# Score products over all rows of the array: zeroed copies of the keys for every head, and a new order

## The chip, the cores and the metric

The program runs on the eight cores of one Trainium2 chip. Every core does the same on its own two of sixteen sequences, and no core talks to another. The time is in device microseconds, of the slowest core.

## What is computed

Six stages follow each other on a sequence of 256 tokens with 128 channels; each normalises the rows, works, and adds to x:

```python
x = x + 0.5 * ffn0(layernorm(x))     # 8 experts of width 256, top 2 by sigmoid, relu squared
x = x + attn0(layernorm(x))          # 16 heads of 8, rotary on half of them, a null key and value
x = x + 0.5 * ffn0(layernorm(x))
x = x + 0.5 * ffn1(layernorm(x))     # 8 experts of width 512, top 2 by softmax, relu
x = x + attn1(layernorm(x))          # 16 heads of 8, a bias by distance, causal
x = x + 0.5 * ffn1(layernorm(x))
```

## The kernel before

Channels or tokens lie on the 128 partitions. A core works on two sequences, here called streams 0 and 1, each with its own buffers and four banks of PSUM. On every engine the steps of both streams, and of some preparation (splitting the expert weights, the bias curves), are interleaved by a string of digits in `TURNS`: 0 and 1 take the next step of a stream, 2 and up a step of the preparation. An engine keeps to that order; a step that has to wait holds up all behind it.

Expert layers split every operand in a rounded part and a rest, so that a product is three products of 256 columns on the fast fp32r form (L232 to L262).

An attention goes like this. Queries and keys are projected (L536). ScalarE, VectorE and GpSimd write them in three parts into staging tiles with a slot of 32 columns for each head, 24 of them used (`q_stage`, `k_stage`, L641 to L646, L505). TensorE transposes the staging into four banks (L547): two with keys, two with queries. A transposed bank holds two sets of four heads, a head on 32 rows. ScalarE copies each bank to SBUF (`kT`, `qT`, L651). The first pass then multiplies queries and keys of each head in two products (L557, L558), 16 heads by 384 columns, and VectorE takes the maxima of the rows (L760), which it places as two more columns into `q_stage` (`place_maxima`). Queries are transposed and copied again with them (L567, L655, `q2T`). The second pass (L585, L586) multiplies keys and queries on 26 rows, so that the maximum is already taken away; in the second attention a bias is added (L833 on VectorE, or L622 and L749 on ScalarE and GpSimd); ScalarE takes exponentials (L674), in the first attention GpSimd masks them (L694), and a value step multiplies four heads with their values (L529). The rest is transposes (L597, L602) and the output product (L607).

A head's products use only the rows of its slot:

```python
j, r = divmod(h, HPS)
rows, o = slice(SLOT * r, SLOT * r + KQ), s.ps[:, h % 4, :]
```

The first head waits for all four copies (`kq_copied`), a later one for the maxima of the head four before it, whose bank it uses (`s1_read`).

Of the kernel before, what the change touches and what calls it, by code (L numbers as in the profile page):

```python
# [21 lines left out]
P = 128  # L22
D = 128
T = 256
ST = T // P
E = 8
# [9 lines left out]
H = 16  # L36
HD = D // H
SLOT = 32
HPS = P // SLOT
SETS = H // HPS  # L40
# [35 lines left out]
class Link:  # L76
# [5 lines left out]
    def __call__(self, instruction):  # L82
# [5 lines left out]

TURNS = {
    "vector": (  # L90
        "004003333333330333303121000200021000331000201001111111111011010011100010010001100000000001101111111111111111"
        "100000010011100000010001000100101110011101110101100001101001000110000111101001000111000110101111001001100100"
        "110001110001100000010101101011101110011111110011101111110001100010000110001000100101001001111010010110111101"
        "111111111"),
    "scalar": (
        "002222020220200000100000130300031011131101111111011131010000013133111111000000000000000000100111011111110111"
        "111101101001000010000000100001101110111011111010111000010000010000100001010011010001100101101111011100110000"
        "111111111111110111100000000000000000000010010111111111110111111111101010000100000001000000101010001001110011"
        "10010111101111111111111111"),
    "gpsimd": (  # L100
        "001000212110000021221111100200002020022121211221111010100011100010000201020011100101001111111111000001111100"
        "1000000001010111111111"),
    "tensor": (
        "000000000000120000000000001001000001000101110111111111111011111111111111101000010000000010010011100001010011"
        "010001011000011100110001110111001111011011111011011001100100100100000001000000000100000101001011111101011111"
        "011111010111000100101011110100000000100000100000100000100100011100010111110110000100011000001011111101111011"
        "111110111001100001111111001111100111100100110001000101001011010001100110010101111001011101110011111011111101"
        "101010010100100000100000000000100100000100000010010000111000100111111101001101011000100101111011111111111111"
        "11111111111111111"),
}  # L110

# [400 lines left out]
def attn_pe(nc, pe, s, g, f, n, b):  # L512
# [47 lines left out]
    for half in range(2):  # L560
        yield
# [49 lines left out]
def attn_act(nc, act, s, g, f, n, b):  # L611
# [244 lines left out]

FIRST = dict(ident=P, neg_half=ST, eps=ST, gate0=E, expert_bias=E, lower=E * E, pick=E)


def instances():
# [7 lines left out]
def program(nc, a, out):  # L870

    ctx = ExitStack()
    with ctx:
# [13 lines left out]
        for name, columns in FIRST.items():  # L887
# [1 line left out]
            at += columns  # L889
        g = group(ident=view["ident"], ident_r=sb("ident_r", [P, P], fp32r),  # L890
                  pick=sb("pick", [WR, E], fp32r), lower=view["lower"],
                  neg_half=view["neg_half"], eps=view["eps"], load_tables=load_tables, const_ready=const_ready, curve_step=curve_step, curves_stored=curves_stored)


        def split_matrices(name, blocks, stack):
# [31 lines left out]
        def stream(number):  # L927
# [5 lines left out]
            def fb(name, shape, dt=fp32, stack=ctx):  # L933
                return sb(own(name), shape, dt, stack)
# [35 lines left out]
            w.kT = fb("kT", [P, SETS, T], fp32r)  # L970
            w.v = fb("v", [P, ST, H, SLOT])
            w.junk, w.top, w.probs = fb("junk", [P, NJ, HC], bf16), fb("top", [P, ST, H]), fb("probs", [P, NPR, 2, HC])
            w.den, w.rden = fb("den", [P, ST, H]), fb("rden", [P, ST, H])

            with ExitStack() as stack:
                w.turned, w.geo_cos = (fb(x, [P, ST, 2 * H, HD // 2], fp32, stack) for x in ("turned", "geo_cos"))
                w.null_qk, w.null_s = fb("null_qk", [P, ST, D], fp32, stack), fb("null_s", [P, ST * H], fp32, stack)
                w.null_d, w.null_p = fb("null_d", [P, ST * H], fp32, stack), fb("null_p", [P, ST * H], fp32, stack)
                w.nulls, w.num = fb("nulls", [P, ST, H, HD], fp32, stack), fb("num", [P, ST, H, HD], fp32, stack)
            w.biased = fb("biased_scores", [P, NB, HC])  # L980

# [168 lines left out]
def layouts(i):  # L1150
# [4 lines left out]
    def rows(v):  # L1155
        return c(np.broadcast_to(v.reshape(1, -1), (P, v.size)))
# [12 lines left out]
    for n in range(NPARTS):  # L1169
# [13 lines left out]
    lower = np.tril(np.ones((P, P), np.float32))  # L1183
    first = dict(ident=eye, neg_half=np.full((P, ST), -0.5, np.float32), eps=np.full((P, ST), LN_EPS, np.float32),
                 gate0=i["L0_ffn_gate_w"].T, expert_bias=rows(i["L0_ffn_expert_bias"]),
                 lower=rows(np.tril(np.ones((E, E), np.float32), -1)), pick=pick)
# [32 lines left out]
```

## Time and profile before

| | us |
|---|---|
| three runs | 299.15, 301.04, 301.15 (median 301.04) |
| the profiled execution | 300.01, its span 298.3 on the slowest core (3), the others from 294.0 |
| busy on core 3 | TensorE 260.2, VectorE 217.7, ScalarE 195.8, GpSimd 146.0 |

Read it so: the span is from the first to the last instruction of a core, and the time has 1.7 us around it. TensorE is the busiest engine, but the busy share is a mean over stages that differ; the stages of core 3 are expert layers to about 50 us, the first attention of both streams to about 102, expert layers to 194, the second attention to 245, and the last expert layer.

### The profile page before, as it was taken

Reading aid. Unit: us, or ns where it says so; the run is one execution under the profiler, and the core shown is the slowest. Engines: PE = TensorE matmul, PEld = TensorE weight load, DVE = VectorE, ACT = ScalarE, POOL = GpSimd, SP = SyncE. Lnnn points to the kernel's source line nnn. Section 1 sums busy time; section 2 is a strip of 40 time slices with the busy share of each in tenths; the row PEclk is TensorE's granted clock in tenths of the full one; section 3 lists DMA queues with packets and bytes.
Section 4 is the critical chain, followed back from the end, with each engine's and each line's share of the span. In section 5 each row is a group of like instructions: output and inputs, shape, how many; then the busy total and the mean of one; then the engine's idle time right before and its main releaser. Section 6 shows DMA issues by size and latency. Waiting matters only on the chain.

```text
span 298.3 us, 5924 instructions; the slowest of 8 cores (294.0 to 298.3 us)
## 1 busy us (share of the span) xinstructions
PE 260.2 (87%) x1992; PEld 224.7 (75%) x1992; DVE 217.7 (73%) x776; ACT 195.8 (66%) x397; POOL 146.0 (49%) x186
## 2 busy tenths in 40 slices
PE   2399697898887789899999999879899699999995
PEld 1299596486554588799999999638566488999995
DVE  3799976499715579768889678867975549888672
ACT  2588887756566286768678677237658537689572
POOL 1033178724899142333657885253405306556752
PEclk9999998555588699989999999955555559999999
DMA  6989970000000000000899960000000000000000
GB/s 60 262 204 250 331 131 5 1 1 2 1 2 0 2 0 1 2 0 3 114 126 128 127 74 2 0 0 3 0 0 3 1 0 2 1 2 1 2 19 20
DMA packets 15711, 14.06 MB, mean 47 GB/s; under 512 B 1520, under 2 KB 13632, under 8 KB 15680
## 3 DMA queue, kind: packets, MB, share of 16 engines
q1 hardware_dynamic: 15680, 13.68, 25.9%
q8 instruction: 16, 0.26, 0.4%
q14 instruction: 15, 0.12, 0.1%
HBM read 12.36 MB, written 1.31 MB: 46 GB/s over the span
## 4 chain that ended last, share of the span: by engine, by line
PE 58%; DVE 10%; SPq 9%; POOL 9%; DMA 6%; ACT 4%; issue 3%; DVEq 0%; POOLq 0%; ACTq 0%
PE s_banks L232 6%; PE s_banks L262 6%; DMA curves_dram<-s_curves 6%; PE s_banks L256 6%; PE s_banks L234 5%; PE s_banks L233 5%; PE s_banks L257 5%; PE s_banks L529 5%; SPq L1005 5%; PE s_banks L585 3%; PE s_banks L536 2%; POOL s_probs L694 2%; PE s_banks L547 2%; DVE s_junk L760 2%; PE s_banks L557 2%
## 5 line engine op out<-in xcount | busy, mean ns | idle before, releaser
L363 POOL TENSOR_TENSOR s_h_lo<-s_h,s_h_hi 128x512 fp32r<-128x512 f32 x56 | 75.8, 1362 | 81.2 <-ACT s_h L345 77.7
L340 ACT ACTIVATE s_h_hi<-s_scaled 128x512 fp32r<-128x512 f32 x96 | 59.7, 630 | 21.3 <-DVE s_scaled L391 12.7
L391 DVE SCALAR_TENSOR_TENSOR s_scaled<-s_banks,b,s_wb 128x256 f32<-128x256 f32 x128 | 54.1, 476 | 12.1 <-PE s_banks L234 11.3
L232 PE MATMUL s_banks<-s_x_hi,ffn_up_hi 128*128 128x256 f32 x192 | 58.4, 304 | 5.1 <-DVE ffn_up_lo L1020 4.3
L233 PE MATMUL s_banks<-s_x_lo,ffn_up_hi 128*128 128x256 f32 x192 | 55.7, 290 | 0.0
L234 PE MATMUL s_banks<-s_x_hi,ffn_up_lo 128*128 128x256 f32 x192 | 55.5, 289 | 0.0
L256 PE MATMUL s_banks<-s_h_hi,ffn_down_hi 128*128 128x256 f32 x192 | 51.0, 288 | 0.0
L257 PE MATMUL s_banks<-s_h_hi,ffn_down_lo 128*128 128x256 f32 x192 | 49.9, 282 | 0.0
L345 ACT ACTIVATE s_h<-s_scaled 128x512 f32<-128x512 f32 x76 | 47.3, 622 | 0.0
L232 PEld LDWEIGHTS s_banks<-s_x_hi,ffn_up_hi 128*128 128x128 f32 x192 | 38.2, 199 | 7.2 <-issue 5.1
L262 PE MATMUL s_banks<-s_h_lo,ffn_down_hi 128*128 128x256 f32 x192 | 39.0, 286 | 1.7 <-DVE s_h_lo L401 1.7
L233 PEld LDWEIGHTS s_banks<-s_x_lo,ffn_up_hi 128*128 128x128 f32 x192 | 38.4, 200 | 0.1
L234 PEld LDWEIGHTS s_banks<-s_x_hi,ffn_up_lo 128*128 128x128 f32 x192 | 38.2, 199 | 0.0
L256 PEld LDWEIGHTS s_banks<-s_h_hi,ffn_down_hi 128*128 128x128 f32 x192 | 36.4, 190 | 0.4
L257 PEld LDWEIGHTS s_banks<-s_h_hi,ffn_down_lo 128*128 128x128 f32 x192 | 36.5, 190 | 0.1
L262 PEld LDWEIGHTS s_banks<-s_h_lo,ffn_down_hi 128*128 128x128 f32 x192 | 29.5, 190 | 2.4 <-DVE s_h_lo L401 2.2
L386 DVE SCALAR_TENSOR_TENSOR s_scaled<-s_banks,s_wb 128x512 f32<-128x512 f32 x32 | 21.5, 684 | 5.8 <-PE s_banks L234 4.1
L529 PE MATMUL s_banks<-s_probs,s_v 128*32 128x256 f32 (+1 forms) x256 | 22.6, 498 | 2.4 <-POOL s_probs L694 2.2
L311 ACT COPY s_wb<-s_banks 128x512 f32<-128x512 f32 x32 | 18.6, 582 | 8.0 <-PE s_banks L242 7.7
L760 DVE CUSTOM_DVE_ANT_0 s_junk<-s_banks,mask 128x128 bf16<-128x128 f32 x64 | 18.6, 353 | 4.6 <-PE s_banks L558 4.6
L585 PE MATMUL s_banks<-s_q2T,s_kT 26*128 26x256 f32 x64 | 19.5, 521 | 2.2 <-ACT s_oT L616 1.9
L674 ACT ACTIVATE s_probs<-s_biased_scores 128x384 f32<-128x384 f32 x32 | 15.9, 522 | 6.4 <-DVE s_biased_scores L834 4.0
(159 smaller groups left out, 517.1 us busy)
## 6 DMA issues: line engine op xcount, KB each, us to landing
ffn_up_raw<-in_up SPq DMA_DIRECT2D x4, 512.0 KB, 11.8
ffn_down_raw<-in_down SPq DMA_DIRECT2D x4, 512.0 KB, 12.4
table_k<-curves_dram SPq DMA_DIRECT2D x16, 128.0 KB, 7.7
table_q<-curves_dram SPq DMA_DIRECT2D x16, 128.0 KB, 9.6
ffn_up_raw<-in_up SPq DMA_DIRECT2D x4, 256.0 KB, 8.3
ffn_down_raw<-in_down SPq DMA_DIRECT2D x4, 256.0 KB, 8.5
curves_dram<-s_curves SPq DMA_DIRECT2D x4, 256.0 KB, 14.2
wqkv<-in_wqkv SPq DMA_DIRECT2D x2, 192.0 KB, 3.4
```

Source lines behind the costliest of these rows:

```text
L232: mm(u, f.up_hi[:, k, :], m.x_hi[:, :], start=True, stop=False)
L233: mm(u, f.up_hi[:, k, :], m.x_lo[:, :], start=False, stop=False)
L234: last = mm(u, f.up_lo[:, k, :], m.x_hi[:, :], start=False, stop=True)
L256: mm(y, f.down_hi[:, k, :], h, start=k == 0, stop=False)
L257: mm(y, f.down_lo[:, k, :], h, start=False, stop=False)
L262: q = mm(y, f.down_hi[:, k, :], h, start=False, stop=last and i == 1 and f.b2 is None)
L340: nc.scalar.activation(m.h_hi[:, j % NH, :], m.scaled[:, j % NS, :], rounded).then_inc(s.hi_full, 1)
L345: nc.scalar.activation(m.h[:, j % NH, :], m.scaled[:, j % NS, :], rounded).then_inc(s.h_full, 1)
L363: nc.gpsimd.tensor_tensor(m.h_lo[:, j % NH, :], m.h[:, j % NH, :], m.h_hi[:, j % NH, :].bitcast(fp32), ALU.subtract).then_inc(s.lo_pool, 1)
L391: i = v.scalar_tensor_tensor(out=m.scaled[:, j % NS, k * T:(k + 1) * T], in0=s.ps[:, j % NU, k * T:(k + 1) * T], scalar=f.b1[:, 2 * j + k: ...
L529: i = mm(o, w.v[:, t, h, :], w.probs[:, h // 2 % NPR, h % 2, lo:hi], start=t == 0, stop=t == 1)
L585: mm(o[:, 0:T], w.kT[rows, j, 0:P], w.q2T[rows, j, 0:T], start=True, stop=True)
```

## The change

A head's products run over all 128 rows. `kT` becomes four times as large, 16 heads by 256: for each of the four places r in a set ScalarE copies a whole bank of keys with a scale per row (`quarters`, a new constant of 128 by 4) that is one on the 32 rows of place r and zero elsewhere. That is four copies for a bank of keys, eight in all, and one for a bank of queries, in place of four in all. Queries stay as they were, four heads on 128 rows, so the rows of the other heads meet zeros. Head 0 waits for five copies, head 1 for nine and head 3 for all ten; the first copy waits until both banks of keys are transposed. `kT` takes the memory of `k_stage`, the probabilities that of `q_stage` and `junk`; `den` and `rden` share with the tile of biased scores.

The order is new on all engines. In it, in the first attention:

- TensorE does heads 0 to 3 of stream 0, then stream 1's projection (as before), but stream 1's key transposes come after head 9 of stream 0 (before: after head 11).
- VectorE does heads 0 to 4 of stream 0 ahead of stream 1's rotary step (before: 0 to 2).
- GpSimd has done five splits of expert weights more when it clears the stages of stream 1 (before: three), and two more than before when it masks the first probabilities.

And in the second attention:

- ScalarE's copies for stream 0 lie between stream 1's expert steps 9 and 13 (before: between 9 and 10, all in a row); for stream 1 nine of ten come before the first exponentials of stream 0.
- TensorE does the first five heads of stream 0's second pass ahead of stream 1's head 0 (before: two).

```diff
-    for bank in range(4):
-        yield
-        act.wait_ge(s.kq_psum, 4 * b + bank + 1)
-        to = (w.kT if bank < 2 else w.qT)[:, bank % 2 * 2:bank % 2 * 2 + 2, :]
-        nc.scalar.copy(to, s.ps[:, bank, :].rearrange("p (j t) -> p j t", t=T)).then_inc(s.kq_copied, 1)
+    for bank in range(2):
+        sets = slice(2 * bank, 2 * bank + 2)
+        keys, queries = (s.ps[:, x, :].rearrange("p (j t) -> p j t", t=T) for x in (bank, 2 + bank))
+        for r in range(HPS):
+            yield
+            if bank == r == 0:
+                act.wait_ge(s.kq_psum, 4 * b + 2)
+            own_rows = w.kT[:, :, :].rearrange("p (j r) t -> p r j t", r=HPS)[:, r, sets, :]
+            nc.scalar.activation(own_rows, keys, ACT.Copy, scale=g.quarters[:, r:r + 1]).then_inc(s.kq_copied, 1)
+        yield
+        act.wait_ge(s.kq_psum, 4 * b + 2 + bank + 1)
+        nc.scalar.copy(w.qT[:, sets, :], queries).then_inc(s.kq_copied, 1)
...
+BANK_COPIES = 2 * (HPS + 1)
+COPIES_BEFORE = {0: HPS + 1, 1: BANK_COPIES - 1, 3: BANK_COPIES}
...
-        if h == 0:
-            pe.wait_ge(s.kq_copied, 4 * b + 4)
+        if h in COPIES_BEFORE:
+            pe.wait_ge(s.kq_copied, BANK_COPIES * b + COPIES_BEFORE[h])
...
-        j, r = divmod(h, HPS)
-        rows, o = slice(SLOT * r, SLOT * r + KQ), s.ps[:, h % 4, :]
-        mm(o[:, 0:P], w.qT[rows, j, 0:P], w.kT[rows, j, 0:P], start=True, stop=True)
-        mm(o[:, P:HC], w.qT[rows, j, P:T], w.kT[rows, j, 0:T], start=True, stop=True).then_inc(s.s1_full, 1)
+        q, o = w.qT[:, h // HPS, :], s.ps[:, h % 4, :]
+        mm(o[:, 0:P], q[:, 0:P], w.kT[:, h, 0:P], start=True, stop=True)
+        mm(o[:, P:HC], q[:, P:T], w.kT[:, h, 0:T], start=True, stop=True).then_inc(s.s1_full, 1)
...
-        j, r = divmod(h, HPS)
-        rows, o = slice(SLOT * r, SLOT * r + KQ + 2), s.ps[:, BANK[h], :]
-        mm(o[:, 0:T], w.kT[rows, j, 0:P], w.q2T[rows, j, 0:T], start=True, stop=True)
-        mm(o[:, T:HC], w.kT[rows, j, P:T], w.q2T[rows, j, P:T], start=True, stop=True).then_inc(s.s2_full, 1)
+        q, o = w.q2T[:, h // HPS, :], s.ps[:, BANK[h], :]
+        mm(o[:, 0:T], w.kT[:, h, 0:P], q[:, 0:T], start=True, stop=True)
+        mm(o[:, T:HC], w.kT[:, h, P:T], q[:, P:T], start=True, stop=True).then_inc(s.s2_full, 1)
...
-            w.q_stage, w.k_stage = fb("q_stage", [P, ST, H, SLOT], fp32r), fb("k_stage", [P, ST, H, SLOT], fp32r)
+            with ExitStack() as stack:
+                w.k_stage = fb("k_stage", [P, ST, H, SLOT], fp32r, stack)
+            w.kT = fb("kT", [P, H, T], fp32r)
+            with ExitStack() as stack:
+                w.q_stage = fb("q_stage", [P, ST, H, SLOT], fp32r, stack)
+                w.junk = fb("junk", [P, NJ, HC], bf16, stack)
+            w.probs = fb("probs", [P, NPR, 2, HC])
...
+                 quarters=np.repeat(np.eye(HPS, dtype=np.float32), SLOT, axis=0))
```

## Rows read from the trace of the kernel before

**Rows 1.** Stretches: busy us (instructions) of PE, PEld, DVE, ACT, POOL; PEclk, DMA, GB/s

```profile
50.60:84.80 34.20, 30.16 (x216) 21.75 (x218) 24.52 (x153) 21.09 (x45) 20.82 (x37) 0.50 0.01 2
84.80:95.00 10.20, 7.71 (x92) 5.26 (x84) 4.67 (x12) 7.61 (x20) 10.20 (x18) 1.00 0.00 0
...
101.80:194.00 92.20, 87.38 (x699) 82.73 (x697) 74.15 (x223) 63.70 (x128) 47.28 (x46) 0.98 0.42 47
194.00:217.90 23.90, 20.42 (x130) 14.58 (x130) 18.77 (x110) 14.31 (x32) 9.40 (x19) 0.50 0.00 1
217.90:245.20 27.30, 24.54 (x181) 16.65 (x178) 14.05 (x60) 15.05 (x33) 6.58 (x12) 0.50 0.00 1
```

**Rows 2.** Chain that ended last, in order of time: start, us, engine and line

```profile
51.26 0.73 PE s_banks L547 x4
...
81.14 0.16 PE s_banks L586 x2
...
84.21 1.23 POOL ffn_up_lo L1020
...
98.13 1.51 PE s_banks L529 x16
...
178.44 1.32 PE s_banks L547 x16
...
195.45 2.94 PE s_banks L536 x4
...
201.09 2.24 PE s_banks L547 x16
...
218.02 0.68 PE s_banks L567 x4
...
243.85 0.87 PE s_banks L597 x4
```

**Rows 3.** Table of rows 1, for stretches in which one engine is full

```profile
71.00:98.00 27.00, 22.03 (x219) 14.54 (x218) 14.76 (x71) 16.87 (x42) 25.23 (x45) 0.69 0.00 1
126.00:129.00 3.00, 3.00 (x15) 3.00 (x15) 2.36 (x10) 1.88 (x5) 1.14 (x1) 0.50 0.00 0
130.00:135.00 5.00, 5.00 (x45) 5.00 (x45) 3.97 (x12) 3.94 (x9) 1.29 (x1) 1.00 0.00 0
82.00:84.50 2.50, 2.50 (x28) 1.62 (x24) 0.12 (x2) 1.22 (x4) 2.29 (x4) 0.50 0.03 7
205.00:210.00 5.00, 5.00 (x45) 3.67 (x45) 5.00 (x29) 4.45 (x10) 3.14 (x6) 0.50 0.01 3
204.50:220.10 15.60, 14.19 (x113) 9.93 (x112) 15.29 (x90) 10.06 (x22) 5.69 (x10) 0.50 0.00 1
```

**Rows 4.** Timeline of TensorE: start, us, line, what

```profile
54.17 0.49 PE L557 MATMUL s_banks<-s_kT,s_qT 24*128 24x128 f32 x4 [0.23 <-ACT s_qT L651]
54.44 0.54 PE L558 MATMUL s_banks<-s_kT,s_qT 24*128 24x256 f32 x4
...
61.53 0.47 PE L557 MATMUL s_banks<-s_kT,s_qT 24*128 24x128 f32 x1
...
62.09 0.47 PE L557 MATMUL s_banks<-s_kT,s_qT 24*128 24x128 f32 x1
...
88.18 0.86 PE L529 MATMUL s_banks<-s_probs,s_v 128*32 128x256 f32 x16 [0.59 <-POOL s_probs L694]
```

**Rows 5.** Groups of instructions by line and form: busy us, mean ns

```profile
L622 ACT COPY s_biased_scores<-s_banks 128x384 f32<-128x384 f32 x10 | 4.7, 472 | 1.6 <-PE s_banks L586 1.6
...
L631 ACT ACTIVATE s_qkv<-s_banks,s_rstd 128x384 f32<-128x384 f32 x4 | 2.2, 572 | 2.0 <-PE s_banks L536 2.0
```

**Rows 6.** Timeline of ScalarE

```profile
52.01 1.09 ACT L651 CAST s_kT<-s_banks 128x512 fp32r<-128x512 f32 x2 [0.86 <-PE s_banks L547]
```

**Rows 7.** Timeline of VectorE

```profile
55.04 0.29 DVE L760 CUSTOM_DVE_ANT_0 s_junk<-s_banks,mask 128x128 bf16<-128x128 f32 x1 [2.46 <-PE s_banks L558]
...
58.49 0.43 DVE L787 TENSOR_TENSOR s_geo_cos<-s_qkv,cos 128x256 f32<-128x256 f32 x1 [1.69 <-ACT s_qkv L631]
```

More of the change, by code:

```diff
@@ L90 @@
     "vector": (
-        "004003333333330333303121000200021000331000201001111111111011010011100010010001100000000001101111111111111111"
-        "100000010011100000010001000100101110011101110101100001101001000110000111101001000111000110101111001001100100"
-        "110001110001100000010101101011101110011111110011101111110001100010000110001000100101001001111010010110111101"
+        "004003333333333033330132100020003100012000201001111111111101010011100000110100100000000001101111111111111111"
+        "100000010011100000010001000100101110011101110110010010100101001010001001110010010110100110101111100111000110"
@@ L94 @@
+        "000011100010010000001011110100101111011100111111011100111010001100010001101000100110001100011001010111111110"
         "111111111"),
     "scalar": (
-        "002222020220200000100000130300031011131101111111011131010000013133111111000000000000000000100111011111110111"
-        "111101101001000010000000100001101110111011111010111000010000010000100001010011010001100101101111011100110000"
-        "111111111111110111100000000000000000000010010111111111110111111111101010000100000001000000101010001001110011"
@@ L99 @@
-        "10010111101111111111111111"),
+        "002222020220200010000000130300011033110111111111011131003100000000010331111111111111000000000000000000010101"
+        "111101111111111101101001000010000000100001101110111011110110111000010000010000001010001000111000001111011110"
+        "111100110001000100101101111111110111010111110010000000000000000000101111110111111111111101100110100010000001"
+        "00001000010100101010000110111111110111111111111111"),
     "gpsimd": (
-        "001000212110000021221111100200002020022121211221111010100011100010000201020011100101001111111111000001111100"
@@ L102 @@
-        "1000000001010111111111"),
+        "001000212110000022122211111000002002002222112111101110100011100010000202001011000010111111111111000001110110"
+        "0010000001010111111111"),
     "tensor": (
-        "000000000000120000000000001001000001000101110111111111111011111111111111101000010000000010010011100001010011"
-        "010001011000011100110001110111001111011011111011011001100100100100000001000000000100000101001011111101011111"
-        "011111010111000100101011110100000000100000100000100000100100011100010111110110000100011000001011111101111011"
@@ L107 @@
-        "111110111001100001111111001111100111100100110001000101001011010001100110010101111001011101110011111011111101"
-        "101010010100100000100000000000100100000100000010010000111000100111111101001101011000100101111011111111111111"
+        "000000000000120010000000000001000001100001111110011111111111111111111111011000010000001000000111001010100110"
+        "001010010001010010111000111010111011111110111011010110100100100001001000000000000001000101000111111011011111"
+        "111011011011101000110001110010000000001010000000000011001000101011000011110100011001000011001011111101110111"
@@ L109 @@
+        "110111111111011110110001110111001001101001100001000000100111011000110010110011110001101110101101110111111110"
+        "010101010001100001000100000000100100000010000010010001101010001010000001111011111111100001111111111110111111"
         "11111111111111111"),
@@ L855, in whole @@
     return {2: lambda: t[:, :], 3: lambda: t[:, :, :], 4: lambda: t[:, :, :, :]}[len(t.shape)]()
-FIRST = dict(ident=P, neg_half=ST, eps=ST, gate0=E, expert_bias=E, lower=E * E, pick=E)
+FIRST = dict(ident=P, neg_half=ST, eps=ST, gate0=E, expert_bias=E, lower=E * E, pick=E, quarters=HPS)
 def instances():
@@ L891, in program @@
                   pick=sb("pick", [WR, E], fp32r), lower=view["lower"],
-                  neg_half=view["neg_half"], eps=view["eps"], load_tables=load_tables, const_ready=const_ready, curve_step=curve_step, curves_stored=curves_stored)
+                  quarters=view["quarters"], neg_half=view["neg_half"], eps=view["eps"], load_tables=load_tables, const_ready=const_ready, curve_step=curve_step, curves_stored=curves_stored)
         def split_matrices(name, blocks, stack):
@@ L969, in stream @@
             w.oT = fb("oT", [P, SETS, T])
-            w.kT = fb("kT", [P, SETS, T], fp32r)
             w.v = fb("v", [P, ST, H, SLOT])
-            w.junk, w.top, w.probs = fb("junk", [P, NJ, HC], bf16), fb("top", [P, ST, H]), fb("probs", [P, NPR, 2, HC])
-            w.den, w.rden = fb("den", [P, ST, H]), fb("rden", [P, ST, H])
+            w.top = fb("top", [P, ST, H])
             with ExitStack() as stack:
@@ L978, in stream @@
                 w.null_d, w.null_p = fb("null_d", [P, ST * H], fp32, stack), fb("null_p", [P, ST * H], fp32, stack)
+                w.den, w.rden = fb("den", [P, ST, H], fp32, stack), fb("rden", [P, ST, H], fp32, stack)
                 w.nulls, w.num = fb("nulls", [P, ST, H, HD], fp32, stack), fb("num", [P, ST, H, HD], fp32, stack)
@@ L1185, in layouts @@
                  gate0=i["L0_ffn_gate_w"].T, expert_bias=rows(i["L0_ffn_expert_bias"]),
-                 lower=rows(np.tril(np.ones((E, E), np.float32), -1)), pick=pick)
+                 lower=rows(np.tril(np.ones((E, E), np.float32), -1)), pick=pick,
+                 quarters=np.repeat(np.eye(HPS, dtype=np.float32), SLOT, axis=0))
     return dict(
```

## Prediction

> **What bounds the kernel now.** I read a table of busy time and clock by stretches first, then the chain that ended last inside the attention stretches, then stretches in which one engine is full, then single products.
>
> The table splits the run in two kinds of work [rows 1]. From 101.8 to 194.0 us, most of the expert layers, TensorE is busy 87.4 of 92.2 us at a granted clock of 0.98, so at 2.4 GHz. In attention (50.6 to 84.8 and 194.0 to 245.2) the clock is 0.50, that is 1.2 GHz, for 85.4 us. TensorE is still busy for 30.2 of 34.2 us and for 45.0 of 51.2 us, but with products of half speed.
>
> The chain says that this half speed is paid for. From 51.26 to 81.3 us TensorE has 47 of its pieces, 19.8 us in sum; from 195.45 to 244.7 it has 65, 34.6 us ([rows 2] has the first and the last piece of each). Of these the score products of both passes are 10.3 and 10.0 us, the rest transposes, projections and value products. Between 82 and 98 us the chain is mostly on GpSimd, which is busy 25.2 of the 27.0 us after 71 [rows 3].
>
> What the clock follows, in the rows [rows 3]: from 205 to 210 us TensorE has no idle time, most of its work is score products on 24 or 26 rows, and the clock stays at 0.50. From 126 to 129 it does expert products on 128 rows, as busy and also at 0.50, and from 130 on the clock is 1.00. From 82.0 to 84.5 it does value products and transposes on 128 rows with few score products between, and the next stretch has 1.00 [rows 1]. I take from this that score products on 128 rows would raise the clock as expert products do. That is an inference from three stretches, not a measurement of such a product.
>
> **The change, part by part.**
>
> *Products.* Score products use row groups of the array, a head each. Four heads together start at 54.17 us and end at 54.98, 0.81 us; heads that come alone follow each other in 0.56 us (61.53, 62.09) [rows 4]. So a head costs 0.20 us in a group and 0.56 alone. After the change four heads can't run side by side. No row has a 128-row score product; the nearest are expert products of 256 columns, 15 in 3.00 us = 0.20 each at half clock [rows 3], and transposes of 128 columns, 16 in 2.24 us = 0.14 each [rows 2]: 0.35 us a head at half clock, with what lies between. At full clock it is 5.00 us by 45 = 0.11, and 1.32 by 16 = 0.08: 0.20 us with the same. So a head costs between 0.15 more and 0.21 less at half clock, and between nothing and 0.36 less at full clock.
>
> The Trainium skill, "TensorE: Matmul & The Clock Gate", Part 3, speaks against the change: small products in separate row groups run at the same time, with 3.07 times the speed measured for four. By that rule alone the change loses, which is the first rival below. The trace agrees: four heads take 0.81 us, where single ones follow in 0.56.
>
> *ScalarE.* Four copies of 128x512 per attention become ten: eight of keys with a per-row scale, two of queries. Two plain ones take 1.09 us together, 0.55 each [rows 6]. The scaled form isn't in the trace; 128x384 takes 572 ns with a per-row scale and 472 without [rows 5], so the scale adds between nothing (if it overlaps) and 0.10 us. Eight at 0.55 to 0.65 and two at 0.55 are 5.5 to 6.3 us instead of 2.2: 3.3 to 4.1 us more per attention, 13 to 16 on four. ScalarE has 29.4 us busy in the 51.2 us of the second attention [rows 1], so there is room; what counts is the wait.
>
> *The new wait, first attention.* Head 0 waits for five copies, head 1 for nine, head 3 for ten. Both key banks must be transposed first: 51.26 plus 0.73 for one, plus four by 0.14 for the other, 52.5 us [rows 2]. Nine copies are made at 57.5 to 58.3 and ten at 58.0 to 58.8. VectorE takes heads 0 and 1 together, so its maxima start at about 58.3 instead of 55.04 us, 3.3 later [rows 7]. Behind head 3 TensorE's queue holds the other stream's projection, which goes from 54.9 to about 59; behind it wait that stream's rotary step on VectorE and its key transposes, and these stand ahead of heads 10 to 15 of the first stream. VectorE's own idle time (1.69 us before 58.49) swallows part. I count the first stream's maxima to end 1.1 us later if the projection runs at full clock and 3.4 if not, and take +2.5. GpSimd, the bound from 71 us on, gets its first probabilities that much later, but the new order does two splits of expert weights (1.23 us each [rows 2]) ahead of them, -2.5, so its floor moves by 0. After 98 us come a value step, 1.51 us at half clock [rows 2] and 0.86 at full [rows 4], and six expert products on the chain: -0.65 and six by 0.08, -1.1. With 0.4 for transposes before the second pass the first attention gives -1.5 us.
>
> *Second attention.* For the stream that goes first the copies fall among the other's expert products, where ScalarE has 63.7 us busy in 92.2 and TensorE is nearly full [rows 1]; three more microseconds in ten fill it: +1. The other stream's projection (2.94 us) and transposes (2.24) are on the chain [rows 2]; at full clock I take half, -1.5, and -0.9. But its copies, and the first stream's first exponentials, which now stand behind nine of them in ScalarE's queue, cost +2.5. About 0 so far. From 204.5 to 220.1 us VectorE is busy 15.3 of 15.6 [rows 3]: there a faster TensorE gives nothing. From 218.02 to 244.7 the chain has 20.7 us of TensorE (32 of the 65 pieces, six of them value steps). At full clock 43% less, as for the value step (0.86 to 1.51): -8.9 at most. Then the exponentials and the biases of the last stream come last (ScalarE 15.1, VectorE 14.1 us of 27.3 [rows 1]), so I take -6.5.
>
> *Memory.* Keys now lie over the staging of keys, probabilities over that of queries. Each is written after the transposes that read the staging, which are ahead of it on the same path, so I count 0. If that cover were gone it would be GpSimd's clearing of the stages that waits; it comes after the stream's previous stage has ended, as before.
>
> *Sum.* -1.5 + 1 + 0 - 6.5 = -7 us. The profiled execution took 300.0 us (span 298.3 and 1.7 around it), so 293. The median of the runs is 301.0, 0.3% more; on its footing I say 294. With all waits on copies hidden (-6) and the whole 8.9 us gained (-2.4) it is 285.5.
>
> **The rivals.**
> 1. *The clock does not rise*, since zeroed rows count for nothing, or since the waits keep TensorE too sparse: the change doesn't do what it is meant to do. About 100 of the 128 heads run at half clock and are 20.3 us of the chain now, 0.20 each, the grouped price; at 0.35 they cost 35, +15 us. It decides from the point where TensorE at 1.2 GHz is the bound: 64 heads by 0.35 us, with value products and transposes, fill an attention. Where VectorE is full a third of it is hidden: +10, and the waits +2, so 312. For it: three of four rows hold zeros, and no row tells rows used from data moved. Against it: 205 to 210 beside 126 to 129 us [rows 3].
> 2. *The clock rises only in parts*, as the first passes, paced by VectorE's maxima, leave TensorE idle. The last passes gain, and the waits on copies take it back: +2.5, +1 and +2.5 against -6. 299 to 303, no change.
> 3. *All is realised*: 54.4 us of TensorE on the chain (19.8 and 34.6) shrink by 43%, -23, so 277. VectorE's and GpSimd's full stretches [rows 3] speak against more than two thirds.
>
> **How the numbers follow.** Forecast (285 to 298): 0.56. Rival 1 (304 to 316): 0.21. Rival 2: 0.19. Rival 3 (below 285): 0.04. One per cent of 301 is 3.0 us, about what a measurement of this kernel can tell from no change: faster is the forecast and rival 3, 0.60; same is rival 2, 0.19; slower is rival 1, 0.21. The range that holds 8 in 10 reaches a little into rival 3, to 282, and into rival 1, to 311. Faster alone has 285 to 298.
>
> **What would show it.** The clock of the stretches from 58 to 84 and 200 to 245 us: near 1.00 if I am right, 0.50 for rival 1, mixed for rival 2. A value step on the chain of 0.86 us instead of 1.51. A score head of 0.35 us at half and 0.20 at full clock, one after the other. Scaled copies 0.55 to 0.65 us apart, VectorE's first maximum some 3 us after where it is now, ScalarE's busy time 13 to 16 us up. GpSimd full from 71 to 98 as before. I am wrong if the clock follows the data and not the rows, or if TensorE stands behind ScalarE's copies at more places than the two named.

## The result and the profile after

The changed kernel takes 310.1 us (median) where the kernel before takes 300.1 beside it: a ratio of 1.033, 95% interval 1.018 to 1.047. It is slower by 10 us, though the interval leaves open whether by more than 2%; I had said 294, faster. Ratios, here and below, leave out runs that were disturbed on one die; medians don't, which matters in one table below (e7: 309.0 with two such runs, 306 without).

The profiled execution took 311.5 us, its slowest core (1) a span of 309.8. That core has a trouble of its own: a weight load landed late and TensorE's clock fell to 0.50 at 35 us. So I read core 7, which at 306.2 us is in the middle of the eight, and of the kernel before the same core 7 (span 296.6).

The first view is the table of stretches of core 7 after, in the columns of [rows 1]: stream 0's key transposes to its maxima, the rest of the first attention, the first expert products behind it, the expert layers, and the two halves of the second attention.

```profile
50.20:72.80 22.60, 16.52 (x78) 13.56 (x79) 13.48 (x82) 17.13 (x32) 11.12 (x16) 0.58 0.00 1
72.80:110.30 37.50, 31.30 (x285) 25.51 (x285) 19.60 (x101) 21.60 (x52) 23.23 (x43) 0.86 0.01 2
110.30:125.00 14.70, 13.27 (x78) 12.83 (x78) 9.82 (x21) 9.33 (x20) 5.21 (x5) 0.71 0.00 1
125.00:205.80 80.80, 75.14 (x605) 71.25 (x603) 65.04 (x201) 56.93 (x112) 42.47 (x45) 1.00 0.49 53
205.80:231.70 25.90, 22.12 (x147) 17.60 (x148) 19.61 (x106) 17.93 (x39) 8.08 (x15) 0.74 0.00 1
231.70:258.50 26.80, 22.65 (x200) 17.62 (x199) 18.96 (x72) 18.72 (x41) 8.89 (x14) 0.87 0.01 2
```

The clock did rise. On core 7, from stream 0's key transposes to stream 1's output product, it was 0.60 in the kernel before (52.3 to 105.9 us) and is 0.76 (50.2 to 110.1); in the second attention, from stream 1's projection, it was 0.57 and is 0.80. The median of the cores goes from 0.85 to 0.90. But TensorE's idle time rises with it, from 7.0 to 12.3 us and from 6.1 to 7.9 us in these two stretches, and the expert products from 110 to 125 us, at 0.71 here, are at 1.00 in the same place of the kernel before.

Where the ten microseconds are lost, from the start times of the same steps on core 7 (us; the last five kernels are experiments below):

| kernel | first attention ends (output product, stream 1) | second: projection, stream 0 | projection, stream 1 | second ends (output product, stream 1) | span |
|---|---|---|---|---|---|
| before | 105.9 | 173.0 | 194.6 | 246.3 | 296.6 |
| after | 110.1 | 181.9 | 205.8 | 257.8 | 306.2 |
| all rows alone (e6) | 107.8 | 174.9 | 195.9 | 244.1 | 294.3 |
| idle copies alone (e9) | 109.8 | 176.9 | 200.7 | 255.3 | 305.6 |
| ten copies, own rows, old order (e5) | 110.5 | 177.6 | 203.7 | 260.2 | 310.5 |
| new order alone (e2) | 117.8 | 186.6 | 212.3 | 271.3 | 319.8 |
| new order, all rows, four copies (e7) | 107.2 | 174.8 | 199.2 | 253.2 | 301.6 |

After against before: +4.2 by the end of the first attention (whose key transposes start 2.1 us earlier in the new order, at 50.2 us), +4.7 more in the expert layers, +2.3 between the two projections, and the second attention then takes 51.9 us where it took 51.8. It gives nothing back; the last expert layer is 1.9 us shorter (48.4 for 50.3). Core 7 isn't the mean in this: over the eight cores the same steps are +5.1, +2.0, +2.3, +2.3 and -1.8 us, so on most of them the second attention is longer than before.

The chain that ended last, of core 7 after, answers to the first part of [rows 2]:

```profile
50.22 1.10 PE s_banks L552 x8
51.34 2.43 ACT s_kT L659 x4
53.77 0.47 ACT s_qT L662
54.24 1.24 ACT s_kT L659 x3
55.83 0.75 ACT s_kT L659
...
65.24 1.24 PE s_banks L552 x8
66.51 2.43 ACT s_kT L659 x4
68.94 0.48 ACT s_qT L662
69.41 2.34 ACT s_kT L659 x4
71.79 0.47 PE s_banks L561
```

ScalarE's key copies stand on the chain of both streams, 9.2 us from 50 to 72. For stream 0 that was foreseen. For stream 1 it wasn't: TensorE has the other stream's heads 1 and 2 in its queue ahead of stream 0's maximum transposes, and at 71.79 it has waited for stream 1's copies.

The timeline of ScalarE answers to [rows 6], that of VectorE to [rows 7]:

```profile
51.34 2.43 ACT L659 ACTIVATE s_kT<-s_banks,first 128x512 fp32r<-128x512 f32 x4 [0.39 <-PE s_banks L552]
53.64 0.60 ACT L662 CAST s_qT<-s_banks 128x512 fp32r<-128x512 f32 x1
54.10 2.47 ACT L659 ACTIVATE s_kT<-s_banks,first 128x512 fp32r<-128x512 f32 x4
```

```profile
57.46 0.29 DVE L771 CUSTOM_DVE_ANT_0 s_junk<-s_banks,mask 128x128 bf16<-128x128 f32 x1 [2.85 <-PE s_banks L562]
```

The four scaled copies take 2.30 us up to the start of the next (51.34 to 53.64), 0.57 each; two plain ones of the kernel before take 1.0 (54.05 to 55.04, shown below at e9), 0.50 each. So a scaled copy costs some 0.07 us more. The first maximum comes 7.2 us after the transposes' start; on core 7 before it was 3.8.

The timeline of TensorE answers to [rows 4]: heads behind each other, here of a first pass at half clock and of a second pass at full clock.

```profile
57.22 0.31 PE L561 MATMUL s_banks<-s_kT,s_qT 128*128 128x128 f32 x1
...
57.65 0.31 PE L561 MATMUL s_banks<-s_kT,s_qT 128*128 128x128 f32 x1
...
89.06 0.35 PE L588 MATMUL s_banks<-s_q2T,s_kT 128*128 128x256 f32 x1
...
89.31 0.33 PE L588 MATMUL s_banks<-s_q2T,s_kT 128*128 128x256 f32 x1
```

A head follows the next in 0.43 us at half clock (57.22, 57.65) and 0.25 at full (89.06, 89.31; down to 0.22 at 77.75). In the kernel before, four side by side at half clock are 0.81 us, 0.20 each. Both clocks occur in both passes: of the 64 heads of the first passes on core 7, 26 still ran at half clock (their second product takes 0.52 us, at full clock 0.33).

### The profile page after: what moved, and what is told of

It is laid out like the page before. It is cut to its first block, busy times and chain, and to the rows that moved or that the text cites. A ratio compares the mean times of both kernels' runs of the same rounds, so it can differ in the third digit from the quotient of the medians.

```text
span 309.8 us, 5948 instructions; the slowest of 8 cores (302.6 to 309.8 us)
## 1 busy us (share of the span) xinstructions
PE 263.5 (85%) x1992; PEld 236.5 (76%) x1992; DVE 218.4 (71%) x776; ACT 209.6 (68%) x421; POOL 145.6 (47%) x186
## 4 chain that ended last, share of the span: by engine, by line
PE 59%; ACT 11%; DVE 10%; POOL 5%; SPq 5%; issue 5%; DMA 4%; DVEq 0%; POOLq 0%; ACTq 0%
PE s_banks L237 7%; PE s_banks L267 6%; PE s_banks L239 6%; PE s_banks L238 6%; PE s_banks L261 6%; PE s_banks L262 6%; ACT s_kT L659 4%; DMA ffn_down_raw<-in_down 4%; PE s_banks L534 3%; PE s_banks L588 3%; PE s_banks L247 3%; PE s_banks L541 3%; DVE s_junk L771 2%; SPq L1021 2%; PE s_banks L562 2%
## 5 line engine op out<-in xcount | busy, mean ns | idle before, releaser
L368 POOL TENSOR_TENSOR s_h_lo<-s_h,s_h_hi 128x512 fp32r<-128x512 f32 x56 | 74.8, 1342 | 84.6 <-ACT s_h L350 77.1
L237 PE MATMUL s_banks<-s_x_hi,ffn_up_hi 128*128 128x256 f32 x192 | 60.1, 313 | 5.8 <-DVE ffn_up_lo L1036 4.1
L238 PE MATMUL s_banks<-s_x_lo,ffn_up_hi 128*128 128x256 f32 x192 | 57.0, 297 | 0.0
L239 PE MATMUL s_banks<-s_x_hi,ffn_up_lo 128*128 128x256 f32 x192 | 56.8, 296 | 0.0
L262 PE MATMUL s_banks<-s_h_hi,ffn_down_lo 128*128 128x256 f32 x192 | 50.2, 283 | 0.0
L237 PEld LDWEIGHTS s_banks<-s_x_hi,ffn_up_hi 128*128 128x128 f32 x192 | 39.7, 207 | 7.8 <-issue 4.7
L267 PE MATMUL s_banks<-s_h_lo,ffn_down_hi 128*128 128x256 f32 x192 | 39.4, 289 | 1.4 <-DVE s_h_lo L406 1.1
L238 PEld LDWEIGHTS s_banks<-s_x_lo,ffn_up_hi 128*128 128x128 f32 x192 | 39.8, 208 | 0.4 <-issue 0.3
L239 PEld LDWEIGHTS s_banks<-s_x_hi,ffn_up_lo 128*128 128x128 f32 x192 | 39.5, 206 | 0.0
L267 PEld LDWEIGHTS s_banks<-s_h_lo,ffn_down_hi 128*128 128x128 f32 x192 | 29.8, 192 | 2.1 <-DVE s_h_lo L406 1.5
L561 PE MATMUL s_banks<-s_kT,s_qT 128*128 128x128 f32 x64 | 20.9, 327 | 5.8 <-ACT s_kT L659 2.9
L588 PE MATMUL s_banks<-s_q2T,s_kT 128*128 128x256 f32 x64 | 22.7, 398 | 3.0 <-ACT s_oT L619 2.1
L562 PE MATMUL s_banks<-s_kT,s_qT 128*128 128x256 f32 x64 | 24.3, 410 | 0.0
## 6 DMA issues: line engine op xcount, KB each, us to landing
table_q<-curves_dram SPq DMA_DIRECT2D x16, 128.0 KB, 10.4
curves_dram<-s_curves SPq DMA_DIRECT2D x4, 256.0 KB, 13.8
```

The costliest lines, as they stand in the source:

```text
L237: mm(u, f.up_hi[:, k, :], m.x_hi[:, :], start=True, stop=False)
L238: mm(u, f.up_hi[:, k, :], m.x_lo[:, :], start=False, stop=False)
L239: last = mm(u, f.up_lo[:, k, :], m.x_hi[:, :], start=False, stop=True)
L262: mm(y, f.down_lo[:, k, :], h, start=False, stop=False)
L267: q = mm(y, f.down_hi[:, k, :], h, start=False, stop=last and i == 1 and f.b2 is None)
L368: nc.gpsimd.tensor_tensor(m.h_lo[:, j % NH, :], m.h[:, j % NH, :], m.h_hi[:, j % NH, :].bitcast(fp32), ALU.subtract).then_inc(s.lo_pool, 1)
```

## The experiments

The change has three parts that can be set one by one: the rows of the products, the six more copies with their waits, and the order. Eight kernels are all their combinations, each against the kernel before on its own chip:

| order | copies | rows | us | ratio, 95% interval | clock |
|---|---|---|---|---|---|
| old | 4 | own | 300 (before) | 1 | 0.85 |
| old | 4 | all (e6) | 301.2 | 1.0035, 0.9998 to 1.0073 | 0.92 |
| old | 10 | own (e5) | 318.0 | 1.0573, 1.0519 to 1.0628 | 0.84 |
| old | 10 | all (e3) | 316.1 | 1.0575, 1.0507 to 1.0642 | 0.90 |
| new | 4 | own (e2) | 323.1 | 1.0784, 1.0727 to 1.0841 | 0.82 |
| new | 4 | all (e7) | 309.0 | 1.0175, 1.0092 to 1.0258 | 0.92 |
| new | 10 | own (e1) | 324.2 | 1.0845, 1.0763 to 1.0926 | 0.82 |
| new | 10 | all (after) | 310.1 | 1.0329, 1.0183 to 1.0474 | 0.90 |

The clock is the median of the cores in the profiled execution.

### Own rows, in the changed kernel (e1)

```diff
-        q, o = w.qT[:, h // HPS, :], s.ps[:, h % 4, :]
-        mm(o[:, 0:P], q[:, 0:P], w.kT[:, h, 0:P], start=True, stop=True)
+        j, r = divmod(h, HPS)
+        rows, o = slice(SLOT * r, SLOT * r + KQ), s.ps[:, h % 4, :]
+        mm(o[:, 0:P], w.qT[rows, j, 0:P], w.kT[rows, h, 0:P], start=True, stop=True)
...
```

> The changed kernel with its ten copies, its waits and its order, but each score product over its own 24 or 26 rows again. Theory W (the copies, the waits and the order cost some 20 us and the raised clock gives some 10 back): the clock falls to about 0.85 and the kernel is slower than the changed one, 313 to 322 us. Rival P (the full-row products themselves are what costs, each 0.23 to 0.43 us on its own instead of four side by side): faster than the changed one, 297 to 304 us.

324.2 us, clock 0.82. Full rows are worth 15 us (1.0845 to 1.0329) where everything else has been changed. Theory W holds, 2 us beyond its numbers.

### The order alone (e2)

The four strings of the changed kernel in the kernel before, the ten copy digits of ScalarE's folded into four. One line of TensorE's:

```diff
-        "000000000000120000000000001001000001000101110111111111111011111111111111101000010000000010010011100001010011"
+        "000000000000120010000000000001000001100001111110011111111111111111111111011000010000001000000111001010100110"
```

> The kernel before, its program untouched, in the changed kernel's order of steps (the ten copy steps folded into the four that it has). If the order alone carries the loss: 306 to 312 us with the clock still about 0.85. If the copies and waits carry it: 298 to 302 us.

323.1 us, more than either number: the order costs 23 us in the kernel it wasn't made for. The groups of the score products on core 7, 50 to 120 us, first of the kernel before and then of this one:

```profile
L585 PE MATMUL s_banks<-s_q2T,s_kT 26*128 26x256 f32 x32 | 9.0, 488 | 0.5 <-ACT s_probs L674 0.3 <-ACT s_oT L616 0.2
L558 PE MATMUL s_banks<-s_kT,s_qT 24*128 24x256 f32 x32 | 8.2, 518 | 0.0
L557 PE MATMUL s_banks<-s_kT,s_qT 24*128 24x128 f32 x32 | 7.3, 456 | 1.3 <-DVE s_top L760 0.9 <-ACT s_qT L651 0.2
L586 PE MATMUL s_banks<-s_q2T,s_kT 26*128 26x128 f32 x32 | 5.5, 277 | 0.0
```

```profile
L585 PE MATMUL s_banks<-s_q2T,s_kT 26*128 26x256 f32 x32 | 12.5, 566 | 3.1 <-ACT s_oT L616 2.1 <-ACT s_probs L674 0.8
L558 PE MATMUL s_banks<-s_kT,s_qT 24*128 24x256 f32 x32 | 9.5, 506 | 0.0
L557 PE MATMUL s_banks<-s_kT,s_qT 24*128 24x128 f32 x32 | 8.7, 451 | 3.3 <-DVE s_top L760 2.4 <-ACT s_qT L651 0.9
L586 PE MATMUL s_banks<-s_q2T,s_kT 26*128 26x128 f32 x32 | 7.0, 304 | 0.0
```

The products of both passes, 32 heads each, have 7.7 us more of busy time (37.7 against 30.0 in sum; within a group time side by side counts once), and its idle time ahead of them is 4.6 us longer (6.4 against 1.8). The new order sets products of the two streams and other steps between each other, so fewer lie next to one with which they can run side by side: 14 heads of the first pass and 16 of the second stand alone in the timeline, before 8 and 8. That this makes the whole 7.7 us isn't shown, as the clock of the stretch is lower too (0.56, before 0.68).

### The change in the old order (e3)

The four strings of the kernel before in the changed kernel, ScalarE's copy digits repeated so that they are ten. The same line:

```diff
-        "000000000000120010000000000001000001100001111110011111111111111111111111011000010000001000000111001010100110"
+        "000000000000120000000000001001000001000101110111111111111011111111111111101000010000000010010011100001010011"
...
```

> The change (full-row products, ten copies, shared memory) in the order of the kernel before, the ten copies in place of the four. If the order carries the loss: 291 to 298 us, what was predicted. If the copies and waits carry it: 306 to 314 us, no better than the changed kernel; the granted clock about 0.90 either way.

316.1 us. With all of the change in place the new order saves 7 us (1.0575 to 1.0329). So the order isn't what loses, though alone it costs most.

### No zeros (e4)

```diff
-                 quarters=np.repeat(np.eye(HPS, dtype=np.float32), SLOT, axis=0))
+                 quarters=np.ones((P, HPS), np.float32))
```

> The changed kernel with ones in place of the zeros of the quarter table, so that no row of the copied keys is zero (the scores then mix four heads: that part of the result is changed). If the clock goes by rows in use, as the theory of the change has it: granted clock as in the changed kernel, 0.90 to 0.93, and 306 to 312 us. If it goes by the data that move: in the score stretches the clock differs, and the mean with it by over 0.02.

One run, 310.5 us, clocks of the cores 0.900 to 0.910. In this run the clock didn't depend on whether the rows of the keys hold zeros.

### Ten copies, own rows, old order (e5)

The kernel of e3 with the edit of e1.

> Ten copies with their waits and the shared memory, in the order of the kernel before, each product over its own 24 or 26 rows: what the copies alone cost in that order. Theory C (copies and waits cost about 30 us there and the full rows give 14 back, as they gave from 324 to 310 us in the new order): 326 to 333 us. Rival F (in the old order the full rows give nothing or cost, and the copies cost some 5 to 16 us): 304 to 316 us.

318.0 us: neither number. Copies and waits, at the places where the repeated digits put them, cost 17 us, and the full rows give nothing back (1.0573 and 1.0575). The timeline of TensorE on core 7 in the second attention shows who stands behind the waits:

```profile
184.91 0.28 PE L262 MATMUL s_banks<-s_h_hi,ffn_down_lo 128*128 128x256 f32 x1
185.99 0.32 PE L562 MATMUL s_banks<-s_kT,s_qT 24*128 24x128 f32 x1 [0.81 <-ACT s_qT L664]
...
188.32 0.32 PE L562 MATMUL s_banks<-s_kT,s_qT 24*128 24x128 f32 x1 [1.83 <-ACT s_kT L661]
...
188.74 0.61 PE L267 MATMUL s_banks<-s_h_lo,ffn_down_hi 128*128 128x256 f32 x2
189.14 0.41 PE L237 MATMUL s_banks<-s_x_hi,ffn_up_hi 128*128 128x256 f32 x1
```

Heads 0 and 1 of stream 0 wait 0.81 and 1.83 us, and the other stream's expert products (L267, L237), which need neither, stand behind them; when they go on it is at half clock (0.21 us from one to the next at 189.14 and 189.35, 0.12 before the wait).

### All rows alone (e6)

```diff
-        j, r = divmod(h, HPS)
-        rows, o = slice(SLOT * r, SLOT * r + KQ), s.ps[:, h % 4, :]
+        j, rows, o = h // HPS, slice(0, P), s.ps[:, h % 4, :]
...
```

> The kernel before with nothing changed but the rows of its score products: all 128 of the four copied sets, so that each score mixes four heads (that part of the result is changed). Theory C (full rows give about 14 us wherever the copies are not late): 284 to 291 us at a granted clock over 0.90. Rival F (the products lose side by side what the clock gives): 297 to 306 us.

301.2 us, as before, at a clock of 0.92. The forecast's gain isn't there even where no copy is added. On core 7 the second attention gains (48.1 us from stream 1's projection to its output product, before 51.8) and the first doesn't. Three other cores (3, 5, 6), at 298.5 to 299.3 us, set the time. Core 5 first, then core 7, in the columns of [rows 1]:

```profile
95.00:100.00 5.00, 2.76 (x36) 1.50 (x36) 2.72 (x9) 1.12 (x4) 3.48 (x9) 0.79 0.00 0
100.00:105.00 5.00, 4.33 (x23) 3.98 (x20) 2.33 (x10) 1.54 (x3) 0.00 (x0) 0.50 0.01 3
105.00:110.00 5.00, 3.88 (x20) 3.68 (x20) 3.10 (x9) 3.06 (x6) 0.78 (x1) 0.68 0.00 0
110.00:115.00 5.00, 4.18 (x23) 4.19 (x24) 3.94 (x7) 2.97 (x6) 2.26 (x4) 0.66 0.00 0
```

```profile
95.00:100.00 5.00, 2.85 (x31) 2.10 (x30) 2.86 (x5) 2.50 (x6) 4.92 (x11) 1.00 0.00 0
100.00:105.00 5.00, 3.80 (x31) 2.95 (x32) 2.54 (x11) 1.38 (x4) 1.15 (x3) 0.66 0.01 3
105.00:110.00 5.00, 3.43 (x26) 2.82 (x24) 3.78 (x12) 3.28 (x7) 0.00 (x0) 1.00 0.00 0
110.00:115.00 5.00, 4.59 (x38) 4.57 (x39) 3.82 (x8) 4.13 (x10) 3.48 (x4) 1.00 0.00 0
```

From 95 to 100 us TensorE is busy for 2.8 of 5 us (before: 3.5 on core 5, 4.05 on core 7): it has caught up with GpSimd's masks and waits, as in this line of core 7:

```profile
101.20 1.51 PE L529 MATMUL s_banks<-s_probs,s_v 128*32 128x256 f32 x16 [2.25 <-POOL s_probs L692]
```

Then the clock falls, on core 5 for three stretches, on core 7 for one. Cores 1, 2, 3 and 6 are like core 5, and on these five the expert layers between the two attentions take 69.7 to 69.8 us; on cores 0, 4 and 7 they take 67.1 to 67.2, as in the kernel before (67.1 to 67.2, core 3 68.7). So part of what the faster products save is given back to the first expert products behind them. It isn't the whole reason why cores 3, 5 and 6 come last: 1 and 2 end at 296.0 and 295.4 us, as their second attention takes 47.7 us, and on 3, 5 and 6 it takes 49.8 to 50.4.

### All rows, new order, four copies (e7)

The kernel of e2 with the edit of e6.

> The same edit of rows, with four copies, in the new order (scores mixed as before). Theory C: 305 to 311 us, the full rows giving 12 to 18 of the 323 us and the six more copies costing 1 to 4 in this order. Rival (the new order was made around the ten copies and costs little once the products are full): 292 to 299 us.

1.0175, so 306 us, as theory C had it: with full rows the new order costs 4 us (e6 to e7) and the six copies in it 5 more (e7 to the changed kernel; the two intervals overlap, so this 5 is uncertain). The table of start times says where on core 7: level with e6 until the second attention begins (174.8 and 174.9), then 3.2 us behind at stream 1's projection and 9.1 at its output product.

### Half of the key copies on VectorE (e8)

```diff
+            dve.wait_ge(s.kq_psum, 4 * b + 2)
+            keys = s.ps[:, 1, :].rearrange("p (j t) -> p j t", t=T)
+            for r in range(HPS):
+                own_rows = w.kT[:, :, :].rearrange("p (j r) t -> p r j t", r=HPS)[:, r, 2:4, :]
+                v.tensor_scalar(own_rows, keys, g.quarters[:, r:r + 1], None, ALU.mult).then_inc(s.kq_copied, 1)
         maxima(h)
...
```

> The changed kernel with the second bank's four key copies given to VectorE, ahead of its first maximum, and the first product waiting for all ten. If ScalarE's copies are on the path of the first attention (5 us a stream): 304 to 308 us. If VectorE, which holds the other stream's maxima then, is late with them: 309 to 313 us.

318.8 us, 8.7 more than the changed kernel, and worse than both numbers. On core 7 stream 1's maximum transposes come at 93.7 us, 85.5 in the changed kernel. VectorE is the wrong engine to hold up there, or the wait is: the first product also waits for all ten copies here, and the run doesn't part the two.

### Idle copies (e9), and in the first attention alone (e13)

```diff
+    spare = w.probs[:, :, :, :].rearrange("p n k x -> p (n k x)")
+    for r in range(6):
+        nc.scalar.activation(spare[:, 2 * r * T:2 * (r + 1) * T].rearrange("p (t x) -> p t x", t=ST), w.qkv[:, :, 0:T],
+                             ACT.Copy, scale=g.eps[:, 0:1])
```

(e13: `range(6 if f.null else 0)`.)

> The kernel before with six more ScalarE copies of 128x512 right behind its four in each attention, for which nobody waits. Theory T (the 17 us that ten copies cost in the old order come from TensorE standing behind a head that waits for them): 300 to 305 us. Rival L (ScalarE's added time itself, 4 times 3.5 us, carries the loss): 311 to 319 us.

> The six idle ScalarE copies in the first attention alone (two streams), none in the second. If the price is paid where ScalarE's copies stand in the chain of each stream, as the times of the projections in e9 suggest (4 of the 11 us by the end of the first attention): 302 to 305 us. If the first attention carries most of it: 307 to 311 us.

e9: 311.1 us, ratio 1.036 (1.032 to 1.040). Rival L holds, at its lower end: of the 17 us some 11 are ScalarE's time, and the other 6 I put down to the waits. (The idle copies take 0.62 us each, those of the change 0.57, so 11 is rather too much.) e13: 304.9 us, 1.016 (1.010 to 1.022), as its first case: 5 of the 11 come from the first attention, the rest from the second. ScalarE's timeline on core 7, of the kernel before and then of e9:

```profile
54.05 1.09 ACT L651 CAST s_qT<-s_banks 128x512 fp32r<-128x512 f32 x2
55.04 0.38 ACT L180 COPY s_xT<-s_banks 128x256 f32<-128x256 f32 x1
...
58.90 0.58 ACT L631 ACTIVATE s_qkv<-s_banks,s_rstd 128x384 f32<-128x384 f32 x1 [0.70 <-PE s_banks L536]
```

```profile
53.76 1.09 ACT L651 CAST s_qT<-s_banks 128x512 fp32r<-128x512 f32 x2
54.71 3.80 ACT L654 ACTIVATE s_probs<-s_qkv,first 128x512 f32<-128x512 f32 x6
58.40 0.37 ACT L180 COPY s_xT<-s_banks 128x256 f32<-128x256 f32 x1
...
61.79 0.58 ACT L631 ACTIVATE s_qkv<-s_banks,s_rstd 128x384 f32<-128x384 f32 x1 [0.70 <-PE s_banks L536]
```

Behind stream 0's copies ScalarE's queue holds stream 1's `xT` copy, on which its projection waits. Six copies delay it from 55.04 to 58.40 and the projection's copies by 2.9.

### One row group (e10)

```diff
-        rows, o = slice(SLOT * r, SLOT * r + KQ), s.ps[:, h % 4, :]
+        rows, o = slice(0, KQ), s.ps[:, h % 4, :]
...
```

> The kernel before with every score product on rows 0 to 23 (0 to 25 in the second pass), so that products keep their few rows but no two can run side by side (four heads then get the scores of one: that part of the result is changed). Theory S (the full rows lose side by side about what their clock gives): 312 to 325 us at a clock of 0.80 to 0.85. Rival N (neither matters to the end): 299 to 304 us.

318.1 us, 1.060 (1.057 to 1.064), clock 0.82. Lost side by side costs 18 us, and e6, which loses it too but has the clock, is 17 faster. The timeline of TensorE on core 7:

```profile
54.31 0.30 PE L557 MATMUL s_banks<-s_kT,s_qT 24*128 24x128 f32 x1
...
54.73 0.30 PE L557 MATMUL s_banks<-s_kT,s_qT 24*128 24x128 f32 x1
```

0.42 us from head to head on 24 rows, 0.43 on 128: at half clock a head alone costs nearly the same with either number of rows.

### Shared memory alone (e11)

```diff
+            with ExitStack() as stack:
+                w.k_stage = fb("k_stage", [P, ST, H, SLOT], fp32r, stack)
+            w.kT = fb("kT", [P, SETS, T], fp32r)
...
-        act.wait_ge(s.kq_psum, 4 * b + bank + 1)
+        act.wait_ge(s.kq_psum, 4 * b + max(bank + 1, 2))
```

> The kernel before with the changed kernel's shared buffers alone (keys over their staging, junk and staged queries under the probabilities), and the one wait that this needs: the key copies wait for both key banks. If sharing costs nothing, as predicted: 299 to 303 us. If it carries part of the 17 us: 305 to 312 us.

301.0 us, 1.0037 (0.9997 to 1.0076): nothing that this can tell from zero.

### Half of the rows (e12)

```diff
-        rows, o = slice(SLOT * r, SLOT * r + KQ), s.ps[:, h % 4, :]
+        rows, o = slice(r // 2 * 64, r // 2 * 64 + 64), s.ps[:, h % 4, :]
...
```

> The kernel before with each score product over the 64 rows of two heads (each score then mixes two heads: that part of the result is changed), so that two products can still run side by side. If 64 rows raise the clock as 128 do, and two run side by side: 286 to 296 us at over 0.90. If they leave the clock where it was: 300 to 310 us at 0.84 to 0.87.

304.8 us, 1.014 (1.011 to 1.018), clock 0.85: two heads run side by side instead of four, and no clock is gained. This middle way, which would need fewer copies, gives nothing.

### One row group in the new order (e14)

The kernel of e2 with the edit of e10.

> The new order with four copies and every score product on the first row group, so that none run side by side. If the new order costs 22 us with few rows because it parts products that ran side by side: about 8 us over the same products in the old order (318 us), 322 to 330 us, little over the 323 us of the new order with the kernel's own products. If that cost has another cause: 336 to 344 us.

334.7 us, 1.111 (1.101 to 1.121), between the two cases: where nothing runs side by side anyway the order still costs 15 us (1.0602 to 1.1113). So 8 of the 23 are lost side by side, if the rest costs the same with either kind of product. Of the other 15, 4 are there with full rows too (e6 to e7). What the last 11 are, beyond that TensorE is then at half clock, stays open.

## Why the prediction was wrong

My sum had three parts: the clock's gain, -10.4 (-1.5 in the first attention, -8.9 in the second), copies and waits, +6, and the splits moved ahead, -2.5; -7 in all. Along one path the runs give 0 or +1 for the rows (before to e6, and e5 to e3), +17 for the copies (before to e5), and -7 for the order (e3 to the changed kernel): +10.

*The clock's gain is the step that failed first:* -10.4 was forecast, and with nothing changed but the rows (e6) it is 0 to +1. That the clock follows the rows was right (0.85 to 0.92 in e6, and zeros made no difference in e4), though it didn't come near 1.00 throughout attention, as I had said. The price of a head was near: 0.43 and 0.22 to 0.25 us where I had 0.35 and 0.20. The mistake was in using it, on the path. In means of the eight cores e6 is 1.1 us longer in the first attention, where I had a gain of 1.5; 1.5 longer in the expert layers behind it, where I had nothing; and 2.0 shorter in the second attention, from stream 1's projection to its output product, where my 8.9 was to come.

There I took about half off TensorE's part of the chain and let most of it shorten the stage (2.4 us for the projection and the transposes, and 6.5 of 8.9 after 218 us). TensorE's part did shrink so. On core 7 it falls from 33.7 us to 19.4 in e6 and to 19.8 in the changed kernel. But the stage falls only from 51.8 to 48.1 in e6, as VectorE's part of the chain rises from 7.6 to 11.9 us, GpSimd's from 4.2 to 6.7, ScalarE's from 4.2 to 6.1 and issue, time in which an engine waits for nothing that the profile shows, from 2.0 to 3.8; in the changed kernel ScalarE has 11.5 and VectorE 11.0, and nothing is left. The costliest lines of that chain, of the kernel before and then of e6 (L529 is the value step; L760, in e6 L758, the maxima; L749, in e6 L747, a bias on GpSimd):

```profile
by line: PE s_banks L529 19.7%; PE s_banks L585 8.4%; PE s_banks L536 5.7%; DVE s_junk L760 5.2%; issue 3.8%; PE s_banks L567 3.7%; ACT s_probs L674 3.7%; PE s_banks L232 3.5%; PE s_banks L547 3.1%; POOL s_biased_scores L749 2.8%; DVE s_bia
by line: DVE s_junk L758 12.2%; PE s_banks L529 9.7%; issue 7.8%; POOL s_biased_scores L747 7.5%; PE s_banks L536 5.0%; DVE s_biased_scores L831 4.7%; POOL s_biased_scores L748 4.4%; PE s_banks L583 4.1%; ACT s_biased_scores L620 3.6%; PE s
```

In the first attention the products themselves lose. Four heads in a group cost 0.20 us each, alone at full clock 0.22 or more, and where the clock is still 0.50 it doubles; on core 7's chain they rise from 10.3 to 12.6 us in e6. Over the whole run, losing side by side costs 18 us (e10) and the full rows with their clock give 17 back (e10 to e6). The Trainium skill, "TensorE: Matmul & The Clock Gate", Part 3, has products in separate row groups run at the same time, and I had set it aside as the first rival; the trace agrees: four heads take 0.81 us together and 2.08 alone (53.71 to 55.79 in e10).

What the rows show besides, and I had not reckoned with, is the far side of the attention: TensorE that gets ahead of GpSimd idles, and its clock falls in the first expert products (in e6 above; in the changed kernel on cores 0, 1, 2 and 7, the 0.71 above). The expert layers between the two attentions take 70.2 to 71.8 us on these four cores of the changed kernel and 67.6 on the others, whose clock stays up; that the fall makes the difference is read from this, not tried.

*The copies are the larger miss,* +17 for +6. Their sizes were right: 0.57 us each (I had 0.55 to 0.65), ScalarE's busy time up by 13.8 us (I had 13 to 16), the first maximum 3.4 us later behind the transposes (I had 3.3). The step that failed reads "there is room; what counts is the wait". Room in a stretch isn't room in a queue: copies that nobody waits for cost 11 of the 17 (e9), since the other stream's next step stands behind them. And TensorE stands behind ScalarE's copies at more places than the two I named, which I had put down as what would make me wrong: stream 0's maximum transposes behind stream 1's heads (71.79 us), and expert products behind head 1 in the second attention (e5). ScalarE's part of core 7's chain in the first attention is 17.4 us, before 5.4.

*The order* I priced by two splits. It is worth -7 with the other parts in place, +4 with full rows and four copies, +23 alone: it has no price of its own. No run tries the two splits by themselves, so their -2.5 stays unmeasured.

*Rivals.* The result lies in the range of the first, 304 to 316, but by luck: it had the price of products side by side right (18 us, its +15), while the clock, which it held at 0.50, did rise. The second had that the waits take the gain back, 299 to 303, and is nearest in kind. Its sign is also the one that came, a mixed clock: 0.68 from 58 to 84 us and 0.85 from 200 to 245 on core 7, where I had named near 1.00 for my forecast, and four of the 16 value steps still take 1.5 us. What it lacked is the size of the copies' price. *Memory* at 0 was right (e11). "GpSimd full from 71 to 98" failed: in that stretch it is busy 18.4 of 27.0 us (core 7).

None of the eight combinations beats the kernel before: where no copies are made (e6, whose scores mix four heads) it is a draw.

## What to carry to other kernels

Before counting on a clock that rises, price the products at the new clock against what they cost now side by side: four in 0.81 us at half clock is the price of one after the other at full clock. Before taking a faster engine's saving off a stage, ask which engine then holds the chain: 14 us less of TensorE gave under 4. Where two streams share in-order queues, count an added instruction at its full length wherever the other stream's next step stands behind it, however idle the engine is on average. Parts of a change that were made for each other have no prices that add up: undo them in every combination.

## What the runs showed of the hardware

The granted clock followed the rows of the score products, not the data: 0.85 with 24 to 26 rows, 0.85 with 64, 0.92 with 128, and the same 0.90 for zeros and for ones in the scale of the changed kernel's keys (one run with ones). A head alone takes 0.42 us on 24 rows and 0.43 on 128 at half clock. A ScalarE copy of 128x512 takes 0.57 us with a per-row scale and 0.50 without.
